# A bias row moved from TensorE to GpSimd in a four-layer graph kernel

### What is the reference?

```python
def hypergraph_conv(x, adj, W, b):
    ...
    m = Be[:, :, None] * jnp.einsum('nce,nch->neh', H, xw)
    out = Dn[:, :, None] * jnp.einsum('nce,neh->nch', H, m)
    return out + b
...
h = jax.nn.relu(hypergraph_conv(x, adj, W1, b1))
h = layer_norm(h, gamma, beta)
y = hypergraph_conv(h, adj, W2, b2)
return y + x
...
x = _layernorm(x + _L2_gnn_ref(x, adj, ...))
```

### What does the change do?

GpSimd gets a step `plus_b2` per group, listed after the second `soft` and ahead of `sqsum` 1. It waits until `spread` has read the second layer's rows and adds `b2 / 2` to all four tiles; VectorE later doubles these rows and adds the bank. The bias matmul goes, each of the `hyper` matmuls starts its own region, and the constants and setup steps of the bias parts go too.

```diff
 POOL_ORDER = [
     ("B", "graph_b", 0), ("B", "agg", 0), ("B", "agg", 1), ("A", "mask", 0), ("A", "soft", 0), ("D", "agg3", 1),
-    ("A", "soft", 1), ("B", "sqsum", 1), ("B", "sqsum", 2), ("B", "sqsum", 3), ("D", "agg3", 3), ("B", "mean_h", 0),
+    ("A", "soft", 1), ("B", "plus_b2", 0), ("B", "sqsum", 1), ("B", "sqsum", 2), ("B", "sqsum", 3), ("D", "agg3", 3), ("B", "mean_h", 0),
...
+            def plus_b2(g, i):
+
+                if isinstance(g, int) and g == 0:
+                    pool.wait_ge(bias_in, 16 * 8)
+                    pool.tensor_scalar(b2h[:, :], b2h[:, :], 0.5, None, ALU.mult).then_inc(half_ready, 1)
+                    pool.wait_ge(half_ready, 1)
+                pool.wait_ge(*filled("spread", 1, g))
+                pool.tensor_tensor(xl[1][:, :, :], xl[1][:, :, :],
+                                   b2h[:, :].rearrange("p (a d) -> p a d", a=1).broadcast_to([P, T, D]),
+                                   ALU.add).then_inc(SEM["x2b_ready"], 1)
...
-            act.dma_start(b2row[:, 0:D], row(b2, 1)).then_inc(bias_in, 16)
+            act.dma_start(b2h[:, :], row(b2)).then_inc(bias_in, 16)
...
-            dve.wait_ge(early_in, 16 * 3)
-            dve.tensor_copy(identb[:, :], ident[:, :]).then_inc(setup_dve, 1)
-            dve.tensor_copy(ones3[:, :], onesf).then_inc(setup_dve, 1)
-            done[0] = 2
+            dve.wait_ge(early_in, 16 * 2)
...
-                    dve.wait_ge(zero_ready, 6)
-                    bias_parts(b2row[:, 0:D], 0, D)
...
                 src = bank_of("hyper", i)
-                dve.wait_ge(*count("x2_ready", g, 2))
+                dve.wait_ge(*count("x2b_ready", g, 1))
...
                 dst = bank_of("hyper", i)
-                both(dst, 0)
                 for k in range(2):
-                    ins = pe.matmul(dst[:, k * D:(k + 1) * D], gT[:, 2 * i + k, :], yw[:, 2 * i + k, :], start=False,
-                                    stop=(k == 1), skip_group_check=True)
+                    ins = pe.matmul(dst[:, k * D:(k + 1) * D], gT[:, 2 * i + k, :], yw[:, 2 * i + k, :], start=True, stop=True)
```

More of the change, by code:

```diff
@@ L33 @@
 HC = HID // P
-NBIAS = D
 EPS_LN = 1e-5
@@ L126 @@
     "g_ready": 1, "gT_ready": 1,
-    "sum1_ready": 2, "stats1": 4, "mv1": 4, "var1": 2, "rstd1": 2, "x2_ready": 2,
+    "sum1_ready": 2, "stats1": 4, "mv1": 4, "var1": 2, "rstd1": 2, "x2_ready": 2, "x2b_ready": 1,
     "spread_hi": 2, "spread_lo": 2, "relu_ready": 4, "hT_hi": 4, "hT_lo": 4, "sq_ready": 4, "sqsum": 3, "msq_ready": 1,
@@ L137, in graph_layers @@
 def graph_layers(nc, x, x_t, adj, adj_t, adj_row0, mask_rows, wqkv, w_out, b_out, w_mean_t, w1_t, b1_c, gamma_c, beta_c, w2_t, b2,
-                 wqk_t, bqk_c, wl_t, bl, wr_t, wd_r, bd_r, ident_c, ones3_c, mrow_c, out):
+                 wqk_t, bqk_c, wl_t, bl, wr_t, wd_r, bd_r, ident_c, mrow_c, out):
     with ExitStack() as ctx:
@@ L160, in graph_layers @@
         ident = sb("ident", [P, P])
-        identb = sb("identb", [P, P], BF16)
-        ones3 = sb("ones3", [P, P], BF16)
-        bias3 = sb("bias3", [96, NBIAS], BF16)
         bout = sb("bout", [P, D])
@@ L167, in graph_layers @@
         blr = sb("blr", [P, D])
+        b2h = sb("b2h", [P, D])
         tbc = sb("tbc", [P, D])
@@ L259, in graph_layers @@
         raw_qk = lent(flat(hT0[:, :, :]), C, D)
-        b2row = flat(bhT[0:1, :, :])
         onesq = gT[:, 1, :]
-        onesf, row0 = gT[:, 2, :], gT[:, 3, 0:T * GRP]
-        rem = [flat(xl[1][0:1, 0:2, :]), flat(xl[1][0:1, 2:4, :])]
+        row0 = gT[:, 3, 0:T * GRP]
         bank = [ctx.enter_context(nc.psum_tensor(f"bank{i}", [P, 512], F32)) for i in range(8)]
@@ L275, in graph_layers @@
         w2_scaled = ctx.enter_context(nc.semaphore("w2_scaled"))
+        half_ready = ctx.enter_context(nc.semaphore("half_ready"))
         ones_ready = ctx.enter_context(nc.semaphore("ones_ready"))
@@ L286, in count @@
             n = g * PER[sem] + (k - back * PER[sem])
-            return (zero_ready, 6) if isinstance(n, int) and n <= 0 else (SEM[sem], n)
+            return (zero_ready, 5) if isinstance(n, int) and n <= 0 else (SEM[sem], n)
         def apart(eng, g):
@@ L311, in filled @@
             if g < back:
-                return zero_ready, 6
+                return zero_ready, 5
             return full[b], sum(min(max(g - back + x, 0), GRP) for x in ahead)
@@ L403, in _ @@
             sp.dma_start(ident[:, :], ident_c).then_inc(early_in, 16)
-            sp.dma_start(onesf, ones3_c).then_inc(early_in, 16)
             def matrix(dst, src, landed=weights_in):
@@ L447, in _ @@
             pool.memset(negh[:, :], -0.5).then_inc(zero_ready, 1)
-            pool.memset(bias3[:, :], 0.0).then_inc(zero_ready, 1)
             pool.memset(one[:, :], 1.0).then_inc(zero_ready, 1)
             pool.memset(yl[:, :, D:D + 1], 1.0).then_inc(zero_ready, 1)
-            pool.wait_ge(zero_ready, 6)
+            pool.wait_ge(zero_ready, 5)
             def residual(g, i):
@@ L543, in _ @@
                 "agg3": agg3,
-                "sqsum": sqsum, "mean_h": mean_h,
+                "sqsum": sqsum, "mean_h": mean_h, "plus_b2": plus_b2,
             }
@@ L562, in _ @@
             act.dma_start(bd[:, :], row(bd_r)).then_inc(bias_in, 16)
-            act.wait_ge(zero_ready, 6)
+            act.wait_ge(zero_ready, 5)
             act.activation(warm[:, :], negh[:, :], ACT.Exp)
@@ L721, in three_parts @@
                 setup(dve.tensor_copy(dst[2], second))
-            def bias_parts(src, lo, n):
-                three_parts([bias3[row:row + 1, lo:lo + n] for row in (0, 32, 64)], src, rem[0][:, 0:n], rem[1][:, 0:n])
             def other_weights(i):
@@ L1014, in _ @@
         def _(pe):
-            pe.wait_ge(setup_dve, 2)
+            pe.wait_ge(early_in, 16 * 2)
             def product(out_ap, pairs, ready=(), fresh=True, last=True):
@@ L1132, in pv, with two_tiles @@
                     now_full(ins[odd], "oT", i + odd)
[L1134 to L1139, removed]
+            def two_tiles(name, i, pairs_of):
                 dst = bank_of(name, i)
-                if bias is not None:
-                    both(dst, bias)
                 for k in range(2):
-                    ins = product(dst[:, k * D:(k + 1) * D], pairs_of(2 * i + k), ready if k == 0 else (), bias is None,
-                                  bias is None or k == 1)
+                    ins = product(dst[:, k * D:(k + 1) * D], pairs_of(2 * i + k))
                 now_full(ins, name, i)
@@ L1317 @@
     ident = _np.eye(P, dtype=_np.float32)
-    ones3 = _np.zeros((P, P), _np.float32)
-    ones3[[0, 32, 64]] = 1.0
     mrow = _np.zeros((4, 1 + P), _np.float32)
@@ L1336 @@
         "wr_t": a["L3_gnn_Wr"].T, "wd_r": a["L3_gnn_Wd"].reshape(D), "bd_r": a["L3_gnn_bd"],
-        "ident_c": ident, "ones3_c": ones3, "mrow_c": mrow,
+        "ident_c": ident, "mrow_c": mrow,
     }
```

### What did one profiled run look like?

How to read it: one execution, slowest core, us unless ns; L and a number is a source line. 1 busy time by engine, 2 the same in 40 slices (tenths; PEclk the granted TensorE clock), 3 DMA queues, 4 the chain that set the end, 5 groups by cost and what they waited for, 6 DMA issues and landing times.

```text
span 1182.8 us, 29171 instructions
## 1 busy us (share of the span) xinstructions
PE 1127.0 (95%) x10416; PEld 951.4 (80%) x10416; DVE 919.8 (78%) x2223; ACT 595.7 (50%) x1266; POOL 572.5 (48%) x731
## 2 busy tenths in 40 slices
PE   5889999999999999999999999999999999999875
PEld 4768888888888888888888888888888888888763
DVE  6675887878788887878877788788778878777865
ACT  2536465454646445474544647454464645546331
POOL 2426356382644628264472735537273553826341
PEclk9899999999999999999999999999999999999897
DMA  7010102010010201001020100102001010100000
GB/s 233 24 28 1 46 3 67 1 48 21 22 44 0 67 0 44 22 22 44 0 67 0 43 24 22 44 0 67 0 23 44 18 49 0 42 8 28 2 23 18
DMA packets 52868, 37.22 MB, mean 31 GB/s; under 512 B 28182, under 2 KB 47707, under 8 KB 52827
## 3 DMA queue, kind: packets, MB, share of 16 engines
q1 hardware_dynamic: 51272, 35.09, 9.7%
q10 hardware_dynamic: 1554, 1.58, 0.5%
HBM read 28.27 MB, written 8.39 MB: 31 GB/s over the span
## 4 chain that ended last, share of the span: by engine, by line
PE 90%; DVE 5%; ACT 2%; POOL 1%; issue 1%; DMA 0%; SPq 0%; POOLq 0%; DVEq 0%; ACTq 0%
PE bank L1022 22%; PE bank L1024 21%; PE bank L1023 20%; PE bank L1093 3%; PE bank L1128 3%; PE bank L1163 2%; PE bank L1220 2%; PE bank L1201 2%; PE bank L1106 2%; PE bank L1294 2%; PE bank L1258 2%; DVE oT_lo L709 2%; PE bank L1083 1%; PE bank L1284 1%; PE bank L1248 1%; PE bank L1182 1%
## 5 line engine op out<-in xcount | busy, mean ns | idle before, releaser
L529 POOL TENSOR_TENSOR prob<-prob,srec 128x512 f32<-128x512 f32 x64 | 71.6, 1118 | 146.9 <-DVE srec L832 146.9
L467 POOL TENSOR_SCALAR var<-mv 128x2 f32<-128x2 f32 x128 | 29.0, 227 | 208.6 <-DVE mv L779 208.6
L786 DVE TENSOR_SCALAR x<-x,mv,rstd 128x256 f32<-128x256 f32 x256 | 119.0, 522 | 3.8 <-POOL rstd L470 3.3
L590 ACT ACTIVATE v<-bank 64x256 f32<-64x256 f32 x256 | 96.7, 378 | 17.7 <-PE bank L1024 15.4
L477 POOL TENSOR_TENSOR bhT<-hT,be 128x512 f32<-128x512 f32 x16 | 18.3, 1144 | 168.3 <-PE bank L1172 168.3
L775 DVE BATCH_NORM_STATS2 stats<-x 128x6 f32<-128x256 f32 x256 | 96.4, 418 | 4.4
L470 POOL TENSOR_TENSOR rstd<-var,negh 128x2 f32<-128x2 f32 x128 | 91.1, 712 | 10.7
L534 POOL TENSOR_TENSOR prob<-prob,mix 128x512 f32<-128x512 f32 x64 | 86.7, 1355 | 6.0 <-POOL prob L529 1.9
L918 DVE TENSOR_TENSOR hT_lo<-r,hT_hi 128x512 fp32r<-128x512 f32 x64 | 69.7, 1089 | 22.4 <-ACT hT_hi L633 22.2
L1022 PE MATMUL bank<-wo_hi,oT_hi 128*128 128x256 f32 x256 | 75.1, 293 | 8.9 <-DVE oT_lo L709 8.9
L1022 PE MATMUL bank<-w_hi,hT_hi 128*128 128x258 f32 x256 | 75.8, 296 | 2.7 <-DVE hT_lo L918 2.1
(11 more groups left out here) (202 smaller groups left out, 3697.9 us busy)
## 6 DMA issues: line engine op xcount, KB each, us to landing
xTin<-in_x_t SPq DMA_DIRECT2D x32, 256.0 KB, 2.8
xin<-in_x SPq DMA_DIRECT2D x16, 512.0 KB, 3.7
out_x<-x SPq DMA_DIRECT2D x32, 256.0 KB
adjA<-in_adj SPq DMA_DIRECT2D x16, 128.0 KB, 2.5
adjB<-in_adj_t SPq DMA_DIRECT2D x32, 64.0 KB, 3.1
adjC<-in_adj_t SPq DMA_DIRECT2D x32, 64.0 KB, 2.3
r<-in_wqkv ACTq DMA_DIRECT2D x2, 512.0 KB, 4.1
x<-in_wqkv SPq DMA_DIRECT2D x1, 512.0 KB, 8.2
```

Of the source, the lines that this page charges most:

```text
L529: pool.tensor_tensor(rows_of(u), rows_of(u), srec[:, k, :].rearrange("p (h a) -> p h a", a=1) .broadcast_to([P, 2 * HP, N]), ALU.mult).the ...
L590: ins = act.activation(v[e * N:(e + 1) * N, i, gr, :, :], src[gr * N:(gr + 1) * N, e], ACT.Copy)
L786: ins = dve.tensor_scalar(x[:, t, :], x[:, t, :], mv[layer][:, t, 0:1], rstd[layer][:, t:t + 1], ALU.subtract, ALU.mult)
```

### What were the times without the change?

| | before |
|---|---|
| time, median of 3 (lowest to highest) | 1185.63 us (1184.97 to 1186.13) |
| profiled execution: span, first to last instruction | 1182.8 us |
| busy: TensorE matmul / weight load | 1127.0 (95%) / 951.4 (80%) us |
| busy: VectorE / ScalarE / GpSimd | 919.8 (78%) / 595.7 (50%) / 572.5 (48%) us |
| TensorE's share of the chain that ended last | 90% |
| mean granted TensorE clock | 0.986 |

### What was predicted before the run?

TensorE was taken as the bound, busy 66.92 of 67.00 us. 24 us of waits added, less 7 us for matmuls and 2 us for setup, made about 15 us more: 1200 us, range 1191 to 1212.

### Did it help?

New time over old: 1.0368, so slower.

| | before | after |
|---|---|---|
| time, median (lowest to highest) | 1185.3 us (1184.67 to 1186.13) | 1228.68 us (1226.67 to 1231.92) |
| ratio after / before, 95% interval | | 1.0368 (1.0356 to 1.0380) |
| profiled execution: time / span | - / 1182.8 us | 1231.92 / 1230.1 us |
| busy: TensorE matmul / VectorE | 1127.0 / 919.8 us | 1142.5 / 916.0 us |
| busy: ScalarE / GpSimd | 595.7 / 572.5 us | 597.9 / 619.3 us |

The kernel is slower by 43 us. TensorE has 32 matmuls less and yet is busy 15 us longer. First the two parts of the page after that moved: the granted clock in tenths over 40 slices, and the chain that ended last.

A forecast was written before the change was run, and what follows sets the result against it.

The forecast's parts named there:

- `stat` has 0.15 us of slack and takes any further delay: Square sums end at 662.48, TensorE's `stat` matmuls start at 662.63, so later sums make TensorE wait.
- The wait is 1.5 us per group, 24 us in all: At `stat`, the add ahead of the square sums makes TensorE wait about 1.5 us in each of sixteen groups.
- What follows only shifts along with the wait: After `stat`, work on all engines moves later with TensorE's wait; nothing wins it back, no further cost counted.
- The two bias matmuls give 7 us back: In TensorE's queue, two matmuls per group go, each saving 0.23 us: 32 x 0.23, about 7 us.
- The setup steps that go give 2 us: VectorE's setup steps for the bias parts go, saving a further 2 us.
- a way to the other side: Square sums have room before `stat`, so only the saving is left: about 1178 us; chance of faster 0.08.

### Why was the prediction wrong?

The direction was right, and so was the main path, a wait of TensorE's `stat` matmuls for GpSimd's square sums. The time, 1228.7 us against 1200 forecast, lies outside the range of 1191 to 1212. The main cause of the slowdown is the place of the add in GpSimd's list: between the second softmax step and the three square sums that TensorE's `stat` matmuls wait for. With the add moved one entry earlier, into GpSimd's idle time, the kernel took 1180.2 us instead of 1228.7. The forecast fell short by 29 us for three reasons: a loss of clock after the waits that it had put at nothing (13 to 14 us), a wait that it had sized too short (9 us), and a saving of 7 us that was about 1 us (6 us).

Step by step, as the prediction had them:

- **`stat` has 0.15 us of slack and takes any further delay.** This held. TensorE waited 1.9 us for the square sums in each of 14 groups, 27.2 us in all, against 0.5 us before.
- **The wait is 1.5 us per group, 24 us in all.** Mis-sized: the sums end 2.35 us later per group, and the period from `stat` to `stat` at full clock rose by as much, from 69.8 to 72.1 us. The add took 2.84 us where 2.4 had been read from a like-shaped add. The sums took 4.43 us where 3.9 had been assumed, although they had taken 4.37 us in the kernel before too. The add starts while a VectorE subtraction whose operands both lie in SBUF is under way, and the first square sum while the next one is; started so they took 2.84 and 1.73 us, the later sums, started clear of it, 1.26 to 1.28 us. Moved to a place where no such subtraction was under way, the same add took 2.40 us. The subtraction in turn ended only 0.55 us after the add did and took 2.40 us, against 1.37 before, which is why 0.45 us of the 2.35 shows as a wait of an earlier matmul. The Trainium skill, "SBUF — State Buffer", section "Who interferes with whom", has a VectorE instruction with two SBUF inputs contend with a GpSimd instruction that reads SBUF; the traces agree in that both got longer where they overlapped. With eight matmuls put into the wait, where no steady group lost clock, the periods were longer than before by 2.4 us in 12 groups and by 1.9 and 2.1 in the first two, so this term is about 33 us over the whole kernel, not 24.
- **What follows only shifts along with the wait.** This is the step that failed by omission, and the largest of the three. After 11 of 14 waits of 1.9 us the granted clock fell to half, 1.2 GHz, for 3.4 or 6.8 us, and the `down` matmuls started every 0.21 us instead of every 0.12. Filling the wait with matmuls, which adds work, removed these stretches and brought the time from 1228.7 to 1217.5 us, although the filler made the first and the last group 2.5 us longer together; so the clock costs 13 to 14 us. The Trainium skill, "TensorE: Matmul & The Clock Gate", section "What's actually happening", says that the low clock is the default and activity releases the full one; that agrees with the filler's result.
- **The two bias matmuls give 7 us back.** This failed. TensorE, busy 66.92 of 67.00 us by its rows, seemed free of waits, but only because the bias matmuls stood where it would otherwise have been seen to wait for ScalarE's copy of the turned probabilities and for GpSimd's low part of `x`. With and without the bias matmuls the next matmuls start 0.39 us after ScalarE's copies end and 0.13 to 0.14 us after GpSimd's low parts end, so these two set the pace, and from one fixed matmul to another it is 4.5 us either way. With the bias matmuls alone taken out the kernel took 1183.8 us, 1.2 us under before, and TensorE was still busy 66.64 us of a like stretch of 67.00. Full busy time says that nothing waits now, not that nothing would wait behind a shorter queue.
- **The setup steps that go give 2 us.** This was near: the first `stat` comes at 103.1 and 103.5 us in the profiled executions of the kernels with the add moved and of the change itself, and at 105.1 to 106.4 us in those of the three kernels that keep these steps.

The sum with what was measured: about 33 us for the later sums, 13 to 14 us for the clock, less 2 to 4 us for setup and matmuls, is 42 to 45 us; measured were 43.4. The prediction also named a way to the other side: if the square sums turned out to have room, only the saving would be left, at about 1178 us. They had no room where the add was put. With the add moved they ended as before, and the time was 1180.2 us; that it lies so near 1178 is in part luck, as that figure rests on the 7 us for the matmuls, which were not there.

### What carries over to other kernels?

An engine that is idle half the time is still no place for work in front of a chain that the bound engine waits for: look at the few microseconds ahead of that wait, and put the work where the engine stands idle and its input is ready. Price a wait put into TensorE's queue with what it does to the granted clock as well as by its length. A matmul's start-to-start time is saved only if the next thing in the queue is ready; find what it waits for, and whether it already starts at a fixed distance behind that, before counting the saving.

### What did the runs show of the hardware?

- A wait of 1.9 us in an otherwise full queue was enough for the granted clock to fall to half in 11 of 14 groups, and not in the other three, with the waits alike to 0.05 us. The same wait with eight matmuls in it, 1.97 us by their rows, brought no fall in any of these groups. With the bias matmuls kept beside the wait it fell in all 13 steady groups. What decides between the groups was not tried.
- A VectorE subtraction of two SBUF operands (128x512) took 0.64 us alone. Where a GpSimd operation was running at its start, it ended 0.55 us after that operation's end, in every steady group of the kernels before and after, and so took 1.2 to 1.4 us beside the short operations and 2.4 us beside the 128x1024 add.
- GpSimd operations that start while such a subtraction is under way are longer too: the 128x1024 float32 add 2.84 instead of 2.40 us, the 128x512 square sum 1.73 instead of 1.28, the softmax add 1.60 instead of 1.28.
